# MLP part on one core: transposes of rounded h placed behind the first gate and up products of the next step

## The edit

The transposes of h of one tile leave the end of a step. The i-th of the six is issued behind the i-th of the first six gate products of the next step; without such products in that step they are issued in a row. On ScalarE `sq` now comes ahead of `hqT_hi` in a step, and on VectorE `t` and `q` come ahead of `hqT_lo`.

```diff
--- before.py
+++ after.py
@@ -1310,11 +1310,6 @@
                     dve.wait_ge(res_in[t % 2], 16 * (t // 2 + 1))
                     wait(dve, stored[t % 2], 16 * (t // 2))
                     dve.tensor_tensor(ot[t % 2][:], down, res[t % 2][:], ALU.add).then_inc(out_done, 1)
-                t = tile(s, HT)
-                if t is not None:
-                    dve.wait_ge(hT_hi_done, t + 1)
-                    take_lo_of_negative(hqT_lo[:], turn_h[:, 0:FP].rearrange("p (i n) -> p i n", n=P),
-                                        hqT_hi[:]).then_inc(hT_lo_done, 1)
                 t = tile(s, G)
                 if t is not None:
                     dve.wait_ge(sq_done, t + 1)
@@ -1323,6 +1318,11 @@
                     dve.wait_ge(t_done, t + 1)
                     dve.scalar_tensor_tensor(q[:], sq[:], ADDEND, t_sum[:], ALU.add,
                                              ALU.subtract).then_inc(q_done, 1)
+                t = tile(s, HT)
+                if t is not None:
+                    dve.wait_ge(hT_hi_done, t + 1)
+                    take_lo_of_negative(hqT_lo[:], turn_h[:, 0:FP].rearrange("p (i n) -> p i n", n=P),
+                                        hqT_hi[:]).then_inc(hT_lo_done, 1)
 
         @block.scalar
         def _(act):
@@ -1345,17 +1345,17 @@
                     act.wait_ge(x_turned, t + 1)
                     act.activation(xqT_hi[t % 2][:], turn_x.rearrange("p (j n) -> p j n", n=P), ACT.Copy,
                                    scale=-1.0).then_inc(xT_hi_done, 1)
+                t = tile(s, G)
+                if t is not None:
+                    act.wait_ge(y_done, t + 1)
+                    wait(act, q_done, t)
+                    act.activation(sq[:], y[:], ACT.Square, scale=ROOT).then_inc(sq_done, 1)
                 t = tile(s, HT)
                 if t is not None:
                     act.wait_ge(h_turned, t + 1)
                     wait(act, down_done, t)
                     act.activation(hqT_hi[:], turn_h[:, 0:FP].rearrange("p (i n) -> p i n", n=P), ACT.Copy,
                                    scale=-1.0).then_inc(hT_hi_done, 1)
-                t = tile(s, G)
-                if t is not None:
-                    act.wait_ge(y_done, t + 1)
-                    wait(act, q_done, t)
-                    act.activation(sq[:], y[:], ACT.Square, scale=ROOT).then_inc(sq_done, 1)
 
         @block.tensor
         def _(pe):
@@ -1380,7 +1380,16 @@
             pe.wait_ge(w_kept, len(W_OUT))
             pe.wait_ge(cleared, 2)
 
+            def turn_piece(t, i):
+                if i == 0:
+                    pe.wait_ge(hq_done, t + 1)
+                    wait(pe, hT_lo_done, t)
+                ins = pe.transpose(turn_h[:, i * P:(i + 1) * P], hq[t % 2][:, i * P:(i + 1) * P], ident[:])
+                if i == len(KH) - 1:
+                    ins.then_inc(h_turned, 1)
+
             for s in range(STEPS_B):
+                turning = tile(s, DN)
                 t = tile(s, G)
                 if t is not None:
                     pe.wait_ge(xT_lo_done, t + 1)
@@ -1388,11 +1397,17 @@
                     x = xqT_hi[t % 2], xqT_lo[t % 2]
                     for c, (lo, hi) in enumerate(GU_CHUNKS):
                         for j in range(KD):
-                            ins = product(pe, gu[:, lo:hi], (x[0][:, j, :], x[1][:, j, :]),
-                                          (wgu_hi[:, j, lo:hi], wgu_lo[:, j, lo:hi]), j == 0, j == KD - 1)
+                            for m, (a, w) in enumerate(((x[0], wgu_hi), (x[0], wgu_lo), (x[1], wgu_hi))):
+                                ins = pe.matmul(gu[:, lo:hi], a[:, j, :], w[:, j, lo:hi], start=j == 0 and m == 0,
+                                                stop=j == KD - 1 and m == 2)
+                                if c == 0 and turning is not None:
+                                    turn_piece(turning, 3 * j + m)
                         if c == 1:
                             ins.then_inc(gate_ready, 1)
                     ins.then_inc(gu_ready, 1)
+                elif turning is not None:
+                    for i in range(len(KH)):
+                        turn_piece(turning, i)
                 t = tile(s, XT)
                 if t is not None:
                     pe.wait_ge(xq_in[t % 2], 16 * (t // 2 + 1))
@@ -1411,13 +1426,6 @@
                             ins = pe.matmul(down, a[:, i, :], w[:, i, :], start=i == 0 and w is wd_hi and a is hqT_hi,
                                             stop=i == FULL and a is hqT_lo)
                     ins.then_inc(down_done, 1)
-                t = tile(s, HT)
-                if t is not None:
-                    pe.wait_ge(hq_done, t + 1)
-                    wait(pe, hT_lo_done, t)
-                    for i in range(len(KH)):
-                        ins = pe.transpose(turn_h[:, i * P:(i + 1) * P], hq[t % 2][:, i * P:(i + 1) * P], ident[:])
-                    ins.then_inc(h_turned, 1)
 
 
 def build(nc, xT, txt, w_tok, b_tok, w_qk, b_qk, w_v, b_v, w_o, b_o, w_mlp, out):
```

## The program it belongs to

```python
def fp4_quant_dequant(x):            # blocks of 16 along the last dim
    scale = jnp.max(jnp.abs(xb), axis=-1, keepdims=True) / 6.0
    scale = jnp.maximum(scale, jnp.float32(1e-12))
    idx = jnp.searchsorted(_MID, jnp.abs(xb / scale))
    q = _GRID[idx] * jnp.sign(xb / scale) * scale
...
def fp4_linear(x, w):
    return jnp.einsum('bsk,nk->bsn', fp4_quant_dequant(x), fp4_quant_dequant(w))
...
    gate = fp4_linear(x, w_gate)     # 256 -> 704
    y = fp4_linear(x, w_up)          # 256 -> 704
    h = jax.nn.silu(gate) * y
    return fp4_linear(h, w_down)     # 704 -> 256
...
    h = h + _L0_ffn_ref(_layernorm(h, axis=-1), L0_ffn_w_gate, L0_ffn_w_up, L0_ffn_w_down)
```

## The kernel as it stood

| | |
|---|---|
| time, median of 3 runs | 1709.15 us (1708.68 to 1710.63) |
| the profiled execution: its own time, its span | 1710.89 us, 1709.2 us |
| busy over the span: PE, DVE, ACT, POOL | 94%, 83%, 55%, 53% |
| mean granted TensorE clock | 0.971 |
| busy tenths of DVE in the last slices | 9 |
| GpSimd waiting for VectorE's `q_b`, 1200 to 1700 us | 382.7 us, 75 waits |
| ScalarE waiting for PE's `turn_h`, 1200 to 1700 us | 170.3 us, 74 waits |
| VectorE's `ot` add, mean | 417 ns |
| two starts of VectorE's `h_b` (L1286) that follow one another | 1402.61 us, 1409.35 us |

### One profiled run, no edit

How to read it: one execution, slowest core, us unless ns; L and a number is a source line. 1 busy time by engine, 2 the same in 40 slices (tenths; PEclk the granted TensorE clock), 3 DMA queues, 4 the chain that set the end, 5 groups by cost and what they waited for, 6 DMA issues and landing times. The chain is left out here.

```text
span 1709.2 us, 38177 instructions
## 1 busy us (share of the span) xinstructions
PE 1607.7 (94%) x14471; PEld 1352.1 (79%) x14471; DVE 1419.2 (83%) x2868; ACT 936.9 (55%) x1712; POOL 906.7 (53%) x1436
## 2 busy tenths in 40 slices
PE   4799999999999999999999998639999999999998
PEld 4687788788788878878878875428999999999997
DVE  5578888888888888888888887429999999999997
ACT  2366676676677677667667665323443443443442
POOL 5567767777777776776776765302222222222222
PEclk9899999999999999999999998759999999999999
DMA  3424424334333333333333432121112112112111
GB/s 127 112 77 129 119 89 126 112 100 119 117 103 112 117 108 108 116 114 103 117 118 100 120 90 66 32 71 51 59 57 63 59 57 62 59 57 63 58 57 47
DMA packets 139612, 152.52 MB, mean 89 GB/s; under 512 B 19238, under 2 KB 134566, under 8 KB 139430
## 3 DMA queue, kind: packets, MB, share of 16 engines
q1 hardware_dynamic: 139430, 150.08, 29.4%
HBM read 51.32 MB, written 34.01 MB: 50 GB/s over the span
## 5 line engine op out<-in xcount | busy, mean ns | idle before, releaser
L701 DVE TENSOR_REDUCE maxima<-maxp 128x2 f32<-128x648 f32 (+2 forms) x448 | 382.6, 854 | 134.3 <-PE maxp L1017 129.7
L895 ACT ACTIVATE probs<-expp 128x648 f32<-128x648 f32 (+2 forms) x512 | 336.9, 658 | 181.7 <-PE expp L1044 175.8
L575 POOL TENSOR_SCALAR_AFFINE_SELECT probs<-probs 128x256 f32<-128x256 f32 (+2 forms) x512 | 236.7, 471 | 211.4 <-ACT probs L895 211.4
L1014 PE MATMUL maxp<-kst,qst 96*128 96x324 bf16 (+2 forms) x1536 | 247.3, 252 | 25.2 <-DVE maxima L701 18.1
L1264 POOL TENSOR_TENSOR hq<-q_b,scale_b 128x64 f32<-128x64 f32 x81 | 23.7, 293 | 423.2 <-DVE q_b L1324 423.2
L1044 PE MATMUL expp<-qst,kst 99*128 99x324 bf16 (+2 forms) x1536 | 219.1, 252 | 8.8 <-ACT probs L895 8.2
L1017 PE MATMUL maxp<-mask_qk,identb 128*128 128x128 bf16 (+2 forms) x896 | 212.8, 245 | 0.0
L1014 PEld LDWEIGHTS maxp<-kst,qst 96*128 96x128 bf16 (+1 forms) x1536 | 129.9, 103 | 84.4 <-DVE maxima L701 45.1
L62 PE MATMUL gu<-wgu_hi,xqT_hi 128*128 128x512 f32 (+1 forms) x486 | 191.5, 394 | 2.0 <-DVE xqT_lo L1279 2.0
L63 PE MATMUL gu<-wgu_lo,xqT_hi 128*128 128x512 f32 (+1 forms) x486 | 183.5, 378 | 0.0
L64 PE MATMUL gu<-wgu_hi,xqT_lo 128*128 128x512 f32 (+1 forms) x486 | 183.3, 377 | 0.0
(11 more groups left out here) (200 smaller groups left out, 4389.4 us busy)
## 6 DMA issues: line engine op xcount, KB each, us to landing
qst<-parts SPq DMA_DIRECT2D x192, 162.0 KB, 3.0
kst<-parts SPq DMA_DIRECT2D x192, 162.0 KB, 2.7
patches<-in_xT SPq DMA_DIRECT2D x32, 588.0 KB, 4.4
xq<-xq_dram SPq DMA_DIRECT2D x81, 128.0 KB, 2.0
res<-h_dram SPq DMA_DIRECT2D x81, 128.0 KB, 2.2
out_rows<-ot SPq DMA_DIRECT2D x81, 128.0 KB, 1.7
h_dram<-h_rows SPq DMA_DIRECT2D x32, 256.0 KB
xq_dram<-x_n SPq DMA_DIRECT2D x32, 256.0 KB
```

Source lines behind the costliest of these rows:

```text
L575: pool.affine_select(out=at, in_=at, compare_op=ALU.is_ge, fill=0.0, base=0, pattern=[[0, nh], [1, rows]], channel_multiplier=-1).then_inc ...
L701: dve.tensor_reduce(maxima[half][0:rows, c, h:h + nh].rearrange("p (a h) -> p a h", a=2), src, AX.X, ALU.max).then_inc(maxp_free, 1)
L895: act.activation(dst, expp[0:rows, 0:banks, 0:per * w], ACT.Exp, scale=SCALE).then_inc(expp_free, 1)
L1014: pe.matmul(maxp[0:rows, a, x * w:(x + 1) * w], qst[other][0:ROWS, h, q0:w], kst[other][0:ROWS, h, 0:w], start=x == 0, stop=False, skip_gr ...
```

## A guess before measuring

TensorE bounds the MLP loop before the change, VectorE's own round after it, at about 7.17 us a step. Some 79 steps x 0.43 us add 34 us to 1709 us: 1743 us, range 1733 to 1754.

## Timing with the edit

The kernel now needs 1.8% more time.

The changed kernel takes 1740.62 us (median of 4 runs, 1737.36 to 1741.66) against 1709.74 us for the kernel before (median of 4 runs, 1708.68 to 1710.63), a ratio of 1.0179 with a 95% interval from 1.0167 to 1.0191: 1.8% slower, 31 us. The profiled execution took 1741.66 us, with a span of 1739.9 us and a mean granted clock of 0.970 against 0.971; from 1200 to 1690 us, in the loop of the MLP part, the granted clock is 1.00 in both, so the clock has no share in what a step loses.

The account below looks back on a forecast made before the run.

Parts of the forecast that it names:

- TensorE bounds the loop before, and VectorE has only about 0.12 us a step to spare.: In the MLP part TensorE's products and transposes bound a 6.74 us step; VectorE, nearly as full, has about 0.12 us spare.
- hqT_lo had filled the time in which ScalarE makes sq; behind q it leaves a hole.: On VectorE between y and t: hqT_lo (0.95 us) fills sq's time; moved behind q, VectorE idles until sq is there.
- The term of the sum: 0.43 us a step over 79 steps, 34 us.: In the MLP loop the next h comes at 1409.78 in place of 1409.35; over some 79 full steps, 34 us.
- TensorE would wait 0.43 us a step.: In the MLP loop VectorE's own round becomes the bound, about 7.17 us a step, with TensorE waiting 0.43 us.
- The transposes cost TensorE the same in either place.: On TensorE six transposes, 0.66 us together, move and none is removed; interleaved, their cost is taken as unchanged.
- The turned tile is ready well before VectorE asks for it.: On TensorE the transposes end in the first third of the step, early enough for VectorE; no time is added.
- a saving from hidden weight loads, 0.33 us a step: On TensorE each transpose hides half its 0.11 us, giving 1682 us if VectorE follows; faster by over 0.2% got 0.05.

## Afterwards

### Why the prediction was right

The forecast was 1743 us within 1733 to 1754 us, slower; measured were 1740.62 us. The main cause of the outcome is the order on VectorE: with hqT_lo behind t and q and nothing else changed, the kernel took 1739.66 us, against 1740.62 us for the whole change and 1709 us before. VectorE then stands idle for 0.52 us in each step, waiting for ScalarE's sq, and a step takes 7.14 us in place of 6.75 us.

- *TensorE bounds the loop before, and VectorE has only about 0.12 us a step to spare.* Right in the main. With q computed for 176 of its 704 columns only, VectorE is relieved by 0.55 us a step (0.34 for 0.89 us); the kernel before then took 1708.76 us against 1709.18 us, which is nothing measurable, and VectorE waited 0.67 us a step for the products, 0.55 us more than the 0.12 us. The room is a little larger than that: records of VectorE that follow one another without a wait overlap by 0.08 us (in the changed kernel hqT_lo begins 0.81 us behind the start of q, which lasts 0.89 us), so h, 1.01 us behind q before, could have come 0.20 us sooner. More than that can't be added to VectorE's round without making the step longer.
- *hqT_lo had filled the time in which ScalarE makes sq; behind q it leaves a hole.* Right. Before, VectorE began t 0.29 us after sq was done, held by hqT_lo. After, it sits idle 0.52 us in each step until sq is there, and then does the 0.95 us of hqT_lo later, between q and the next h. t begins 1.75 us after y begins instead of 2.01 us, so 0.26 us come back, and putting hqT_lo between q and the next h takes more: q to h was 1.01 us and is 1.68 us. The difference, 0.67 - 0.26 = 0.41 us, is what the step grows by, within 0.02 us of the 0.394 us by starts of h. The same from hqT_lo itself: it holds VectorE for 0.87 us, of which 0.26 us come back at t and 0.20 us were room.
- *The term of the sum: 0.43 us a step over 79 steps, 34 us.* A little large: 1743 us were forecast, 2.4 us more than measured. The step grew by 0.394 us (7.141 against 6.747 us) over 77 steady steps, 30.3 us. hqT_lo began 0.81 us behind q where 0.84 us were assumed. The sum left out the parts around the loop, and it is luck that they nearly cancel: ahead of it the changed kernel loses 1.8 us, behind it it gains 1.4 us.
- *TensorE would wait 0.43 us a step.* The profile shows 0.33 us, 23.3 us in 70 steps, ahead of the first product. The step became 0.39 us longer, and the weight loads show where the rest is. In the changed kernel with the short q, where TensorE doesn't wait, the first load of the products begins 0.71 us after the start of the last group of down's loads (1427.78 to 1428.49 us), while that group still runs; in the changed kernel it begins 1.11 us after it (1425.12 to 1426.23 us). So TensorE lost 0.40 us a step, of which 0.33 us are recorded as a wait and 0.07 us are an overlap that no longer takes place.
- *The transposes cost TensorE the same in either place.* Right, though it was only assumed. With VectorE relieved by the shorter q, the transposes interleaved and in a row both run at 6.74 to 6.75 us a step, and a transpose between products takes 0.11 us as in the row. The Trainium skill says in "TensorE: Matmul & The Clock Gate", section "Architectural detail: the array is 16× 32×32, not 1× 128×128", that TensorE's queue can pull weight loads ahead of matmuls in flight, while ScalarE and VectorE take theirs strictly in order. The traces agree with both: in the changed kernel the weight load of a transpose begins at 1426.36 us inside the product that runs from 1426.23 us, and in the kernel with VectorE's order alone changed VectorE sat idle for 0.52 us at t, up to 1427.16 us, with hqT_lo behind it in the queue, whose input hqT_hi had been done since 1425.45 us.
- *The turned tile is ready well before VectorE asks for it.* Right for this order only: in the changed kernel the last transpose ends 2.33 us after the first product begins, hqT_hi is done at 1422.95 us and hqT_lo begins at 1424.09 us. In the hole itself, 1421.77 to 1422.29 us, hqT_hi isn't there yet, so at these times hqT_lo could not fill it even if it stood there. What the prediction did not see is why the change moves hqT_lo at all. With the transposes interleaved and the old orders on VectorE and ScalarE, the kernel took 1769.72 us: six transposes spread over 2.06 us instead of 0.82 us lengthen the round from q through hq, the transposes, hqT_hi, hqT_lo and t back to q to 7.51 us. The new order avoids that round and pays with VectorE's own.

So the two halves don't add up: VectorE's order alone cost 31 us, the interleaving with the old orders on VectorE and ScalarE 61 us, and both together 31 us. Each makes another round the longest (7.15 us through sq, 7.51 us through hq and the transposes), and the step follows the longest.

### What to carry to other kernels

In a software pipeline in which every engine works its queue in order, add up for each engine its whole round, waits on other engines included: an operation that stands where its engine would wait anyway costs little, and the same operation moved behind the wait costs its whole length, less what the work behind the wait comes sooner and less the room that the engine had (here 0.87 - 0.26 - 0.20 = 0.41 us a step). Spreading a short group of operations among long ones cost their engine nothing here but made the group finish later (the six transposes spanned 2.06 us instead of 0.82 us), so look for every round that passes through its last member. When moving something on the engine that bounds the loop forces a new order on one that has 2% to spare, price the second one first.

### What the runs showed that I had not expected

A full busy row of TensorE doesn't mean that it bounds: in the kernel with only VectorE's order changed, matmul records filled 489.76 of 490 us while VectorE set the step. The Trainium skill advises in "Perfetto Trace Analysis", section "Identifying the Most-Contended Engine", to judge TensorE by MFU (the share of its peak arithmetic that the kernel does) and by the busy share of its weight loads, and VectorE, ScalarE and GpSimd by their occupancy; I took the weight loads. With only VectorE's order changed that gives TensorE 428.72 / 490 = 87% and VectorE 442.68 / 490 = 90%, and the trace agrees that VectorE bounds. In the kernel before it gives, in the same window, 449.11 / 490 = 92% and 468.13 / 490 = 96%, and there the measurement decides otherwise: the chain of waits is all TensorE, and relieving VectorE by 0.55 us a step changed nothing (1708.76 against 1709.18 us). Only the chain, or an edit that relieves one engine, told the two cases apart.

A transpose of 128x128 float32 takes 0.11 us of TensorE in the chain of waits whether its neighbours are transposes or products of 512 columns, and a product behind it takes its usual 0.23 us. I had given some chance to a saving from hidden weight loads, 0.33 us a step; the step changed by less than 0.01 us (6.740 against 6.746 us).
